# Text products and text norms of each 512 tokens moved into the rounds of the attention, with loads by chunk of 512 tokens

**Profile.** The page is one execution under the profiler, slowest core; times in us unless marked ns, Lnnn a source line. Parts: engine busy times, 40 slices in busy tenths (PEclk is TensorE's granted clock), DMA queues, the critical chain, the costliest instruction groups (busy, mean ns, idle before and its releaser), DMA issues.

```text
span 637.9 us, 11206 instructions
## 1 busy us (share of the span) xinstructions
PE 556.9 (87%) x3410; PEld 351.7 (55%) x3410; DVE 361.4 (57%) x845; ACT 245.4 (38%) x543; POOL 263.7 (41%) x264
## 2 busy tenths in 40 slices
PE   4799899998976522799999999999999999959996
PEld 2467677564543100355666666667666656635553
DVE  2326888578844110387765565565565547645675
ACT  3336676842441110366534334334334333212322
POOL 3003655532477776200053343343344045547650
PEclk9879999999998655699999999999999999989999
DMA  8999353392050010110023333333344222444342
GB/s 235 296 379 316 133 195 114 122 306 75 5 178 2 0 50 3 33 34 8 26 85 116 105 112 117 106 112 116 106 112 113 72 91 80 123 154 123 115 124 67
DMA packets 54561, 74.25 MB, mean 116 GB/s; under 512 B 8256, under 2 KB 44544, under 8 KB 54512
## 3 DMA queue, kind: packets, MB, share of 16 engines
q1 hardware_dynamic: 44992, 52.67, 25.3%
q0 software_dynamic: 8944, 18.83, 11.0%
q10 hardware_dynamic: 576, 2.10, 0.9%
HBM read 50.56 MB, written 23.01 MB: 115 GB/s over the span
## 4 chain that ended last, share of the span: by engine, by line
PE 64%; issue 13%; DVE 8%; another core or an unknown queue 5%; DMA 3%; SPq 2%; ACT 2%; POOL 1%; DVEq 0%; POOLq 0%; ACTq 0%
PE bank L1411 17%; PE bank L1499 16%; PE bank L1432 10%; PE bank L1519 8%; PE bank L1488 3%; PE bank L1508 3%; DMA WR<-in_ctx_t 2%; DVE G L1075 2%; PE bank L1249 2%; PE bank L1276 1%; POOL X L499 1%; DVE X L1063 1%; DVE STAGE L882 1%; DVE X L1051 1%
## 5 line engine op out<-in xcount | busy, mean ns | idle before, releaser
L1411 PE MATMUL bank<-XTC,WS 128*128 128x512 f16 x768 | 185.6, 389 | 23.1 <-issue 22.4
L548 POOL DMA_INDIRECT ROWS<-xrow,idx x79 | 75.8, 959 | 164.7 <-PE bank L1488 159.7
L1411 PEld LDWEIGHTS bank<-XTC,WS 128*128 128x128 f16 x768 | 75.5, 99 | 111.8 <-issue 38.5
L1499 PE MATMUL bank<-WR,XTB 128*128 x474 | 115.2, 379 | 0.7 <-issue 0.7
L1075 DVE SCALAR_TENSOR_TENSOR G<-bank,SIL 128x512 f32<-128x512 f32 x63 | 43.4, 689 | 100.8 <-ACT SIL L701 86.6
L1432 PE MATMUL bank<-WS,GS 128*128 128x256 f16 x516 | 69.6, 282 | 30.4 <-issue 17.0
L701 ACT ACTIVATE SIL<-bank 128x512 f32<-128x512 f32 x63 | 37.5, 595 | 148.4 <-remote 93.3
L565 POOL DMA_INDIRECT ROWS<-yrow,posi x64 | 64.3, 1004 | 63.8 <-DVE X L1063 25.0
L531 POOL DMA_INDIRECT slot_token<-tokid,sloti x64 | 66.4, 1038 | 34.9 <-issue 19.2
L1432 PEld LDWEIGHTS bank<-WS,GS 128*128 128x128 f16 x516 | 51.0, 100 | 49.8 <-issue 33.8
L1163 DVE SCALAR_TENSOR_TENSOR G<-bank,SIL 128x256 f32<-128x256 f32 x79 | 33.6, 425 | 75.6 <-ACT SIL L766 75.6
(11 more groups left out here) (165 smaller groups left out, 735.5 us busy)
## 6 DMA issues: line engine op xcount, KB each, us to landing
yrow<-ROWS SPq DMA_DIRECT2D x79, 128.0 KB
WR<-in_routed_w SPq DMA_DIRECT2D x39, 256.0 KB, 5.7
X<-in_x SPq DMA_DIRECT2D x4, 1024.0 KB, 13.4
xrow<-STAGE SPq DMA_DIRECT2D x8, 512.0 KB, 2.9
xtd<-STAGE SPq DMA_DIRECT2D x8, 512.0 KB, 2.6
out<-X SPq DMA_DIRECT2D x7, 512.0 KB
WR<-in_ctx_t SPq DMA_DIRECT2D x4, 768.0 KB, 11.3
WR<-in_shared_w SPq DMA_DIRECT2D x3, 1024.0 KB, 13.8
```

The costliest lines, as they stand in the source:

```text
L548: pool.indirect_dma_start(out=XG[:, u, :], out_offset=None, in_=xrow, in_offset=bass.IndirectOffsetOnAxis(ap=idx[:, b:b + 1].bitcast(U32), ...
L1411: last = pe.matmul(acc[:, :], WS[:, wx, at:at + P], XTC[:, u, xx, k, :], start=(k == 0 and m == 0), stop=(k == KD - 1 and m == 2))
L1499: last = pe.matmul(bank[u][:, :], XTB[:, u, xx, k, :], w, start=(k == 0 and m == 0), stop=(k == KD - 1 and m == 2))
```

**Starting point.**

| what | value |
|---|---|
| time, median of 3 runs | 647.77 us (639.11, 648.96, 647.77) |
| the profiled execution: its time, its span | 639.64 us, 637.9 us |
| PE busy, share of the span | 556.9 us, 87% |
| DVE, ACT, POOL busy | 361.4, 245.4, 263.7 us |
| mean granted TensorE clock | 0.935 |
| chain that ended last | PE 64%, issue 13%, DVE 8%, DMA 3% |

**Computes.**

```python
# x = x + tanh(g_xattn) * xattn(layernorm(x), ctx)
v = einsum('bsd,hd->bsh', layernorm(x), Wv) + bv        # H = 128
t = einsum('bsd,hd->bsh', ctx, Wt) + bt                 # the text product
dots = einsum('bih,bjh->bij', v, t)                     # 256 x 256 for each sequence
x = x + tanh(g_xattn) * dots / max(|v|[:, :, None] * |t|[:, None, :], 1e-8)
# x = x + tanh(g_ffn) * ffn(layernorm(x)): one shared expert (H = 1024), and 16 routed
# experts (RH = 256) with the best two of each token, chosen by sigmoid scores and a bias
```

**Modification.** The eight text products and norms no longer run ahead of the rounds: `text(0)` and `text(1)` do, and round `c` runs `text(c + 2)`. The text norms of a chunk are summed into the columns beside the value norms, and both go through one square root and one reciprocal a round. The statistics of `x` are taken by chunk, in five groups of standard deviations. The context and `X` are loaded in 8 transfers each in place of 4; the raw shared weights are loaded between chunks 3 and 4, and the last two chunks of `x_t` ahead of the routed weights. The first 5 raw routed experts, loaded as soon as the context was used, are now loaded with the next 6, behind the rounds. The loops over rounds are written out.

```diff
-        NORM_TILES = ((0, NT // 4), (NT // 4, NT))
+        NORM_TILES = ((0, TPC), (TPC, 2 * TPC), (2 * TPC, 4 * TPC), (4 * TPC, 6 * TPC), (6 * TPC, 8 * TPC))
+        NORM_OF = (0, 1, 2, 2, 3, 3, 4, 4)
+        NORM_ROWS = {0: 1, 1: 2, 3: 3, 5: 4}
+        NORM_SUMS = {0: 2, 2: 3, 4: 4}
+        STATISTICS = {1: 4, 2: 5, 3: 6, 4: 7}
+        HIGH_PIECES = {2: (0, 1), 3: (2, 3), 4: (4, 5), 5: (6, 7)}
+        LOW_PIECES = {3: (0, 1), 4: (2,), 5: (3, 4), 6: (5, 6, 7)}
...
# SyncE
-            q = TOK // 4
-            for i in range(4):
-                sp.dma_start(CTX[0:KT, :, i * q:(i + 1) * q], ctx_k[:, :, i * q:(i + 1) * q]).then_inc(ld_ctx[i], 16)
...
+            def load_chunk(c):
+                sp.dma_start(CTX[0:KT, :, c * CW:(c + 1) * CW], ctx_k[:, :, c * CW:(c + 1) * CW]).then_inc(ld_ctx[c], 16)
...
+                sp.dma_start(X[:, c * TPC:(c + 1) * TPC, :], x_tiles[:, c * TPC:(c + 1) * TPC, :]).then_inc(ld_x[c], 16)
+                if c < 6:
+                    load_xt(c)
+            for c in range(4):
+                load_chunk(c)
             for w, at in ((shared_w1, 0), (shared_w2, KD * SH)):
...
+            for c in range(4, NC):
+                load_chunk(c)
+            for c in (6, 7):
+                sp.wait_ge(v_mm, c - 5)
+                load_xt(c)
...
-            sp.wait_ge(t_mm, NC)
-            for m in range(EARLY):
-                load_raw(m)
...
             sp.wait_ge(added, 2 * NC)
             sp.wait_ge(r_mm, NC)
-            for m in range(EARLY, LATE):
+            sp.wait_ge(t_mm, NC)
+            for m in range(LATE):
                 load_raw(m)
# ScalarE, from the first round
+            for c in range(NC):
+                if c in NORM_ROWS:
+                    deviation_rows(NORM_ROWS[c])
+                scales(c, c == 0)
+                if c >= 1:
+                    lag(c - 1, c == 1)
+                if c < LAST:
+                    lead_v(c + 1)
+                    if c >= 1:
+                        logits(c - 1, bank[1][:, 0:P], c == 1)
+                    lead_norm(c + 1)
+                    if c in NORM_SUMS:
+                        deviation1(NORM_SUMS[c])
+                    deviation(c)
+                    if c in HIGH_PIECES:
+                        act.wait_ge(ld_shared, 48)
+                        for w in HIGH_PIECES[c]:
+                            weights_hi(w)
+                    if c + 2 < NC:
+                        text(c + 2)
# TensorE
             def text(c):
-                u = c % 2
-                if u == 0:
-                    pe.wait_ge(ld_ctx[c // 2], 16)
+                acc = bank[c] if c < 2 else bank[5]
+                pe.wait_ge(ld_ctx[c], 16)
                 if c >= 2:
-                    pe.wait_ge(t_sq, c - 1)
+                    pe.wait_ge(v_sq, c)
...
+            def text_norms(c):
+                pe.wait_ge(t_sq, c + 1)
+                pe.wait_ge(sdrow_ready, NORM_OF[c] + 1)
+                if c >= 1:
+                    pe.wait_ge(vn_sq, c)
+                for k in range(TPC):
+                    pe.matmul(bank[2][:, TPC + k:TPC + k + 1], SQT[:, c % 2, k * P:(k + 1) * P],
+                              ones[:, 0:1], start=True, stop=True)
...
             text(0)
-            text(1)
+            pe.wait_ge(c_ready, 1)
             pe.wait_ge(ld_small, NSMALL)
             column_sums()
-            text(2)
-            text(3)
-            text(4)
+            text(1)
             deviation_rows(0)
-            text(5)
             values(0, True)
-            text(6)
-            text(7)
...
+            text_norms(0)
+            value_norms(0)
+            for c in range(NC):
+                dots(c)
+                if c in NORM_ROWS:
+                    deviation_rows(NORM_ROWS[c])
+                row_norms(c)
+                if c >= 1:
+                    transpose2(c - 1)
+                if c < LAST:
+                    values(c + 1)
+                    text_norms(c + 1)
+                    if c >= 1:
+                        pe.wait_ge(cos_done, c * 2 + 2)
+                        router(c - 1, bank[1][:, 0:P])
+                    value_norms(c + 1)
+                    if c + 2 < NC:
+                        text(c + 2)
+                    if c >= 1:
+                        router_rows(c - 1)
```

More of the change, by code:

```diff
@@ L107, in flamingo_block @@
         clip1 = sb("clip1", [P, NT], F32)
[L108 to L111, removed]
+        lengths = sb("lengths", [P, 2 * TPC], F32)
+        inverse = sb("inverse", [P, NC, 2 * TPC], F32)
         st2 = sb("st2", [P, TPC, 6], F32)
@@ L218, in flamingo_block @@
         ld_small = sem("ld_small")
-        ld_ctx = [sem(f"ld_ctx{i}") for i in range(4)]
-        ld_x = [sem(f"ld_x{i}") for i in range(4)]
+        ld_ctx = [sem(f"ld_ctx{c}") for c in range(NC)]
+        ld_x = [sem(f"ld_x{c}") for c in range(NC)]
         ld_shared = sem("ld_shared")
@@ L407, in store_chunk @@
                 sp.dma_start(xtd[ds(c * P, P), :], XHL.rearrange("p a k n -> p (a k n)")).then_inc(st_xt, 16)
-            for c in (6, 7):
-                sp.wait_ge(v_mm, c - 5)
-                load_xt(c)
             with sp.Fori(0, 3) as c:
@@ L575, in _ @@
         def _(act):
-            act.preload_act_table(ACT.Sqrt)
-            act.wait_ge(ld_text, 32)
             def text(c):
-                u = c % 2
                 act.wait_ge(t_mm, c + 1)
-                act.activation(TT[:, c * CW:(c + 1) * CW], bank[u][:, :], ACT.Identity, bias=btc[:, :])
+                acc = bank[c] if c < 2 else bank[5]
+                act.activation(TT[:, c * CW:(c + 1) * CW], acc[:, :], ACT.Identity, bias=btc[:, :])
                 if c >= 2:
-                    act.wait_ge(t_norm, c - 1)
-                act.activation(SQT[:, u, :], bank[u][:, :], ACT.Square, bias=btc[:, :]).then_inc(t_sq, 1)
+                    act.wait_ge(n_mm, c - 1)
+                act.activation(SQT[:, c % 2, :], acc[:, :], ACT.Square, bias=btc[:, :]).then_inc(t_sq, 1)
             def deviation1(i):
@@ L594, in deviation_rows @@
                 act.wait_ge(sd_t, i + 1)
-                for b, at, n in (((3, 0, 2 * P),), ((3, 2 * P, 2 * P), (4, 4 * P, 4 * P)))[i]:
-                    last = act.activation(SDROW[0:TPC, at:at + n], bank[b][0:TPC, at % CW:at % CW + n], ACT.Copy)
-                last.then_inc(sdrow_ready, 1)
+                first, end = NORM_TILES[i]
+                act.activation(SDROW[0:TPC, first // TPC * P:end // TPC * P],
+                               bank[2][0:TPC, P:P + (end - first) // TPC * P], ACT.Copy).then_inc(sdrow_ready, 1)
             def lead_v(c, first=False):
@@ L606, in lead_v, with lead_norm @@
                 act.activation(VT, bank[5][:, :], ACT.Copy, scale=tg[:, 0:1]).then_inc(v_sq, 1)
-            def lead_norm(c, first=False):
+            def lead_norm(c):
                 act.wait_ge(n_mm, c + 1)
-                if not first:
+                if c >= 1:
                     act.wait_ge(rv_ready, c)
-                act.activation(vn[:, :], bank[2][:, 0:TPC], ACT.Sqrt).then_inc(vn_sq, 1)
+                act.activation(lengths[:, :], bank[2][:, 0:2 * TPC], ACT.Sqrt).then_inc(vn_sq, 1)
             def scales(c, first=False):
@@ L621, in scales @@
                         last = act.activation(M[:, 2 * u + i, :], bank[6][:, u * D:(u + 1) * D], ACT.Copy,
-                                              scale=rv[:, 2 * u + i:2 * u + i + 1])
+                                              scale=inverse[:, c, 2 * u + i:2 * u + i + 1])
                     last.then_inc(m_ready, 1)
@@ L649, in deviation @@
                 act.activation(sd2[:, :], ve2[:, :], ACT.Sqrt).then_inc(sd2_ready, 1)
-            text(0)
+            act.preload_act_table(ACT.Tanh)
             act.wait_ge(ld_small, NSMALL)
             act.activation(tg[:, :], gates_in[:, :], ACT.Tanh).then_inc(tanh_done, 1)
+            act.preload_act_table(ACT.Sqrt)
+            act.wait_ge(ld_text, 32)
+            text(0)
+            deviation1(0)
             text(1)
-            deviation1(0)
-            text(2)
-            text(3)
@@ L658, in _ @@
-            text(4)
             act.wait_ge(sdrow_zero, 1)
             deviation_rows(0)
-            text(5)
             lead_v(0, True)
-            text(6)
+            lead_norm(0)
             deviation1(1)
-            text(7)
[L666 to L691, removed]
@@ L812, in link1, with statistics @@
                 dve.wait_ge(s1, own1[0])
-            def statistics(g):
-                dve.wait_ge(ld_x[g], 16)
-                for t in range(g * (NT // 4), (g + 1) * (NT // 4)):
+            def statistics(c):
+                dve.wait_ge(ld_x[c], 16)
+                for t in range(c * TPC, (c + 1) * TPC):
                     last = dve.bn_stats(st[:, t, :], X[:, t, :])
@@ L834, in inverse_deviations, with inverse_norm @@
                 dve.tensor_scalar(clip1[:, tiles], rstd1[:, tiles], INV_EPS, None, ALU.mult).then_inc(clip1_ready, 1)
```

(129 more changed lines are left out.)

17 lines of the change are left out of this document (2 added, 15 removed).

**Forecast.** The prediction took TensorE to bound the rounds and the shared expert's start to set the end: chunk 1's transposes at about 51 us plus about 53 us gives 104 us, 7 us earlier, hence 640 us, from 629 to 650.

**Effect.** Run time went up by 1.7%.

The changed kernel takes 651.36 us (median of 10 runs, 647.39 to 655.64); the kernel before, beside it, 642.07 us (636.96 to 648.96). The ratio is 1.0168, 95% interval 1.0123 to 1.0212: slower, by less than 2%. The profiled execution of the changed kernel took 655.06 us, span 653.3 us, against 637.9 us; the first lies near the longest of its kernel's runs, the second near the shortest.

What follows compares the result with a forecast made beforehand.

Steps and rivals of the forecast that it cites:

- the early start: Lead of the kernel: round 0 starts on the first chunk's loads, near 24 us in place of 46.
- the rounds are bound by TensorE, and the text work lengthens them: Attention rounds: TensorE busy 18.99 of 20 us; text product (1.72 us) and norms (0.79 us) enter rounds with little room.
- when the store of chunk 0 lands: Second round: loads ahead of the first store end near 48 us, so chunk 1's transposes come about 51 us, not 67.3.
- 53 us from those transposes to the shared expert: Chunk 1's transposes to shared expert: 43.8 us before, plus 10.8 us of text work, some 2 us of it in idle time.
- the later loads of raw routed weights cost nothing, or little: Raw routed weights behind the rounds: loading the first ones later costs nothing, being first cut many steps behind their new place.
- The way to the other side: Six rounds: text work lengthens each by say 5 us, not 2.5, through shared bank and waits; about 656 us; slower: 0.07.
- The prediction's sum: Whole kernel: shared expert starts near 104 us, 7 us earlier; its 36 steps and the routed blocks follow unchanged; 640 us.

**Why the prediction was wrong.**

The main cause of the slowdown: the rounds of the attention end later, so the shared expert starts later, at 117.1 us in place of 111.1 in the profiles. The first dots come 26 us earlier, but the lead is lost: 14.1 us in the second round, where the second normalisation waits 11.0 us for a store behind all loads, some 2 us in each steady round to the text work, and 5.5 us in the last, most of it to pieces of the shared weights. With the scatter of the routing table left out of both kernels (every routed block then gathers token 0), which takes away most of the variation, the start is 8.3 us later and the time 9.8 us longer (588.25 against 578.42 us). With the stores of the first two rounds issued between the loads and those pieces spread over the rounds, still without the scatter, the start is 5.4 us earlier than in the kernel before and the time 6.75 us shorter (571.67 us). The prediction was 640 us, by a start at 104 us, 7 us earlier than before. The forecast went the wrong way.

- **Right: the early start.** It put the first round near 24 us in place of 46; the first dots came at 20.2 us.
- **Right: the rounds are bound by TensorE, and the text work lengthens them.** It added a text product and its norms, 1.72 + 0.79 us, to a round. The transposes behind the second normalisation follow those of the chunk before by 10.5 to 10.8 us in the steady rounds, and TensorE is busy 20.00 of 20 us there; in the kernel before it was mostly 8.5. This alone takes back about 2 us of the lead a round.
- **The step that failed first: when the store of chunk 0 lands.** The next chunk's rows may be written only when the store of chunk 0's normalised rows has landed. The prediction saw that this store would stand behind all loads in one queue, and sized the wait by the loads' rate, 380 GB/s between 32 and 48 us: loads at their end near 48 us, transposes of chunk 1 at 51. The rate was 266 GB/s; the store was issued at 45.26 us, took 9.73 us, landed at 54.99, and the transposes came at 56.56. The median store of that kind takes 2.9 us. The Trainium skill, "DMA: Bandwidth & Descriptors", in "Two DMAs through the same engine are not ordered", says that within one queue of one DMA engine descriptors start in order; this trace agrees, with 9.73 us behind a backlog against 2.9. Why the rate was lower than 380 GB/s was not tested. The prediction also counted one store where the round has two: with only the rows stored ahead of the last loads, the store of the high and low halves of the rows took 10.31 us in its place and the shared expert started just 2.1 us earlier; the start of the changed kernel itself differed by 3.7 us between two profiles. With both stores of the first two rounds issued between the loads it started at 111.0 us, 6 us earlier. The transposes of chunk 1 then came at 52.8 us, not at 51: VectorE takes the statistics of `X` of chunk 4 ahead of that round's clipped product, and this load, issued behind the raw shared weights, landed at 38.5 us.
- **The step that failed second: 53 us from those transposes to the shared expert.** The prediction took the 43.8 us of the kernel before and added text products and norms. It was 60.5. Some 2.3 us of the difference are the lower clock behind the idle stretch of 7.17 us: the transposes took 1.97 us and the next value product 2.93, where they take 0.87 and 1.72 later; the granted clock averaged 0.79 between 48 and 64 us, between its levels of 1.2 and 2.4 GHz. Some 5 us stand in the last round: three low halves of the shared weights, which the change moved together there, take VectorE 6.21 us ahead of the last inverse norms; TensorE idles 3.7 us and comes back slow. The prediction had not read where these pieces went. The interval between the last two transposes ahead of the shared expert is 13.9 us so, and 9.4 us in each of the four kernels that spread the pieces over the rounds. With those stores issued between the loads, spreading the pieces, and the high halves a round earlier, moved the start from 111.0 to 105.5 us.
- **Borne out as far as shown: the later loads of raw routed weights cost nothing, or little.** Without the scatter the changed kernel's time leaves at most 1.6 us for everything but the start. With five of these loads put back earlier, ahead of the last stores, the time was no better (656.20 us, 1.0184 of the kernel before, against 1.0168 for the change as it stands); but there they held up a store, which took 7.58 us, so that run doesn't isolate them.
- **The way to the other side** was named as text work that lengthens each of six rounds by 5 us in place of 2.5, with 656 us. The steady rounds show about 2; the loss came from the queue and from the last round.
- **Wrong on the kernel before:** the text ahead of the prediction says that the records thin out between 200 and 260 us. The records are complete (768 matmuls of the hidden products, 64 steps of 12), and TensorE is slow there while GpSimd scatters: without the scatter it is busy 73.42 of the 74 us from 190 to 264, with it 30.52. The prediction's sum passes over this stage as unchanged. That holds on average as far as the runs tell: the change cost 9.3 us by the medians with the scatter and 9.8 without. But one execution can lose two steps of 3.9 us in it, as the profiled one after did against the profiled one before.

Open: why the kernel with those stores issued between the loads, and nothing else changed, took 622.03 us against 607.42 for the kernel before on its chip, with the same start. The kernel before itself varied by over 30 us there, and no run took the scatter out of that kernel alone.

**What to carry to other kernels.**

Work that is moved out of a lead into loops bound by the same engine gains at most what that engine idled before, here 12.3 of the first 32 us, and every new wait in the loop is paid from this. Where loads and stores share a queue, look at what stands ahead of the first store whose buffer is waited for, and at every store of the round; then issue the loads between the stores. When a stage varies by more than the effect, take the stage out of both kernels and compare them there.

**What the hardware showed that was not expected.**

- While GpSimd issues 64 indirect scatters, one every 1.3 us, TensorE can fall to one matmul each 1.4 to 2.8 us: 30.52 us busy in the 74 us from 190 to 264 in the kernel before, 73.42 without the scatters. Leaving them out took the kernel before from 614.22 to 578.42 us (ratio 0.9469, 0.9392 to 0.9546). How strong it is differs between chips and runs: 64.58 us busy in one profile with all scatters in place. What TensorE waits for there the profile does not show, and it was not tried further.
- One low half of the shared weights takes VectorE 0.95 us while GpSimd is idle, and beside GpSimd's elementwise instructions 1.57 us, in the last round of the changed kernel 2.07 (6.21 for three).
